# Low parts of theta and phi in the preparation: subtracted by GpSimd from fp32 copies that ScalarE makes, instead of by VectorE from PSUM

## The chip, the core and the metric

The kernel runs on one NeuronCore of a Trainium2 chip, as one program and one launch. A core has five engines, each with its own instruction stream: TensorE (PE; its weight loads are listed as PEld), VectorE (DVE), ScalarE (ACT), GpSimd (POOL) and SyncE (SP, which only issues DMAs here). They meet at semaphores. The metric is the device time of one execution in microseconds (us), the median over the runs.

## The reference

Four layers run one after the other over x of 8 x 128 x 64 x 64 (batch, channels, height, width). The change touches the first layer, an attention over the N = 4096 pixels of one image with 64 channels:

```
theta = einsum('kc,bcn->bkn', w_theta, x)      # 64 x 4096 for one image
phi   = einsum('kc,bcn->bkn', w_phi, x)
g     = einsum('kc,bcn->bkn', w_g, x)
attn  = softmax(einsum('bkn,bkm->bnm', theta, phi), axis=-1)
out   = einsum('ck,bkn->bcn', w_last, einsum('bnm,bkm->bkn', attn, g)) + x
```

The other layers are a dilated convolution with an FFT attention and gate, a convolution with separable up and down filters around a leaky ReLU, and a linear attention with two 1x1 convolutions. None of them is edited.

## The kernel before

The eight images are eight rounds of a hardware loop on every engine. A round is: the preparation of layer 0 (`prep`), its main loop over eight column blocks of 512 pixels (`blocks`), and the three other layers. TensorE multiplies in a rounded fp32 format (fp32r), so each operand is kept as a high part (rounded) and a low part (what the rounding took away). ThH and PhS[0:64] hold the high parts of theta and phi, ThL[0:64] and PhS[64:128] the low parts, PhA a second copy of phi's high part.

The preparation has eight steps k, one for each 512 columns of X. Its order is written out by hand in program order on each engine, and each engine follows its own list strictly. In one step:

- PE (L287 to L317) multiplies theta (L293) into bank k % 2, then runs two passes of the previous step's scores (`maxpass`, L324, for the row maximum), then phi (L302) into bank 2 or 5, then two more passes, then g (L312, four 128x64 products). The first pass waits (L297) until phi's low part of the step before is written (`phL_done`), because the pass streams that PhS block. The phi matmul stands behind these passes in PE's list.
- ACT (L707 to L715) copies theta's bank to ThH (L711), phi's bank to PhS (L713) and g's bank to gH (L715), which rounds them.
- DVE (L914 to L931) takes the maximum of each pass (L937), and subtracts the high part from the bank: ThL (L921), the lower half of PhS (L926), gL (L928).
- POOL (L1257 to L1275) sets constant rows, copies the first theta block to TA (L1269), copies PhS[0:64] to PhA (L1274) in each step, and clears the padding that the next layer reads. In the main loop it then makes every second low part PL of the exponentials (L1244).

After step 7 come the last four passes, the maxima (L942 to L947), the row of maxima (L331), and the main loop.

Of the kernel before, what the change touches and what calls it, by code (L numbers as in the profile page):

```python
# [16 lines left out]
CB = 64  # L17
BW = 512
# [4 lines left out]
NB = N // BW  # L23
# [36 lines left out]
def build(nc, T, out):  # L60
    f32, f32r = mybir.dt.float32, mybir.dt.float32r
    ALU, ACT, AX = mybir.AluOpType, mybir.ActivationFunctionType, mybir.AxisListType
    ctx = ExitStack()
    with ctx:
# [3 lines left out]
        def sem(name):  # L68
            return ctx.enter_context(nc.semaphore(name))
# [37 lines left out]
        def place(name, at, shape, dt=f32):  # L107
            size = -(-int(np.prod(shape[1:])) * 4 // 64) * 64
            assert at + size <= ARENA, name
            return nc.alloc_sbuf_tensor_at(name, shape, dt, offset=arena_at + at), at + size  # L110


        ThH, at = place("ThH", 0, [128, N], f32r)
        PhS, at = place("PhS", at, [128, N], f32r)
        ThL, at = place("ThL", at, [CB + 2, N], f32r)
        PhA, at = place("PhA", at, [CB + 2, N], f32r)
        TA, at = place("TA", at, [128, 2, BW], f32r)
        gH, at = place("gH", at, [128, MC, CB + 1], f32r)
        gL, at = place("gL", at, [128, MC, CB + 1], f32r)
        P, at = place("P", at, [128, 4, BW])  # L120
        PH, at = place("PH", at, [128, 4, BW], f32r)
        PL, at = place("PL", at, [128, 4, BW], f32r)
        Y, at = place("Y", at, [128, BW])
        rec, at = place("rec", at, [128, BW])
# [5 lines left out]


        pads_at = at
        PH1, at = place("PH1", pads_at, [128, HP1, HP1], f32r)
        PL1, _ = place("PL1", at, [128, HP1, HP1], f32r)
        PH2, at = place("PH2", pads_at, [128, HP2, HP2], f32r)
# [64 lines left out]
        thH_done, phH_done, thL_done, phL_done, phA_done, g_done = [sem(n) for n in ("thH_done", "phH_done", "thL_done", "phL_done", "phA_done", "g_done")]  # L200
        ta_ready, a_ready, a_used, mx_ready, row_ready, row_written = [sem(n) for n in ("ta_ready", "a_ready", "a_used", "mx_ready", "row_ready", "row_written")]
        s_ready, exp_done, ph_done, pl_even, pl_odd, pv_done, y_saved, z_ready, upd_ready, x1_done = [sem(n) for n in ("s_ready", "exp_done", "ph_done", "pl_even", "pl_odd", "pv_done", "y_saved", "z_ready", "upd_ready", "x1_done")]
        minus_set = sem("minus_set")
        f_padded = sem("f_padded")
        xr_padded, xg_padded = sem("xr_padded"), sem("xg_padded")
        mx_step, rec_ready, gh_done = sem("mx_step"), sem("rec_ready"), sem("gh_done")
# [20 lines left out]
        def plain(engine):  # L227
            engine.nop(nofuse=True)
# [56 lines left out]
        def _(pe):  # L285

            def prep(b):  # L287
                for k in range(NB):
                    xk = X[:, k * BW:(k + 1) * BW]
                    pe.wait_ge(x_in[k], (b + 1) * 16)  # L290
                    if k >= 2:
                        pe.wait_ge(thL_done, b * NB + (k - 1))
                    pe.matmul(bank[k % 2][:, :], wth2[:, :], xk, start=True, stop=True).then_inc(th_ready, 1)  # L293
                    if k == 1:
                        pe.wait_ge(ta_ready, b * NB + 1)
                    if k >= 1:
                        pe.wait_ge(phL_done, b * NB + k)  # L297
                        maxpass(b * NB, 0, 4 * k - 4)
                        maxpass(b * NB, 0, 4 * k - 3)
                    if k >= 2:  # L300
                        pe.wait_ge(phL_done, b * NB + (k - 1))
                    pe.matmul(bank[(2, 5)[k % 2]][:, :], wph2[:, :], xk, start=True, stop=True).then_inc(ph_ready, 1)  # L302
                    if k >= 1:
                        maxpass(b * NB, 0, 4 * k - 2)
                        maxpass(b * NB, 0, 4 * k - 1)
                    if k >= 2:
                        pe.wait_ge(g_done, b * NB + (k - 1))
                    else:

                        pe.wait_ge(t_done, b * NB + START)  # L310
                    for s in range(4):
                        last = pe.matmul(bank[6 + k % 2][:, s * CB:(s + 1) * CB], X[:, k * BW + s * 128:k * BW + (s + 1) * 128],  # L312
                                         wg[:, :], start=True, stop=True)
                    last.then_inc(g_ready, 1)
                pe.wait_ge(phL_done, (b + 1) * NB)
                for s in range(MC - 4, MC):
                    maxpass(b * NB, 0, s)  # L317
# [388 lines left out]
        def _(act):  # L706
            def prep(b):  # L707
                for k in range(NB):
                    ck = slice(k * BW, (k + 1) * BW)
                    act.wait_ge(th_ready, b * NB + (k + 1))  # L710
                    act.activation(ThH[:, ck], psS[k % 2][:, :], ACT.Copy).then_inc(thH_done, 1)  # L711
                    act.wait_ge(ph_ready, b * NB + (k + 1))
                    act.activation(PhS[:, ck], bank[(2, 5)[k % 2]][:, :], ACT.Copy).then_inc(phH_done, 1)  # L713
                    act.wait_ge(g_ready, b * NB + (k + 1))
                    act.activation(gH[:, 4 * k:4 * k + 4, 0:CB], bank[6 + k % 2][:, 0:4 * CB].rearrange("p (s k) -> p s k", s=4), ACT.Copy).then_inc(gh_done, 1)  # L715

# [196 lines left out]
        def _(v):  # L913
            def prep(b):  # L914
                for k in range(NB):
                    ck = slice(k * BW, (k + 1) * BW)
                    if k >= 1:
                        maximum(b * NB, 4 * k - 4)
                        maximum(b * NB, 4 * k - 3)
                    v.wait_ge(thH_done, b * NB + (k + 1))  # L920
                    v.tensor_tensor(ThL[0:CB, ck], bank[k % 2][0:CB, :], ThH[0:CB, ck].bitcast(f32), ALU.subtract).then_inc(thL_done, 1)  # L921
                    if k >= 1:
                        maximum(b * NB, 4 * k - 2)
                        maximum(b * NB, 4 * k - 1)
                    v.wait_ge(phH_done, b * NB + (k + 1))
                    v.tensor_tensor(PhS[CB:128, ck], bank[(2, 5)[k % 2]][CB:128, :], PhS[CB:128, ck].bitcast(f32), ALU.subtract).then_inc(phL_done, 1)  # L926
                    v.wait_ge(gh_done, b * NB + (k + 1))
                    v.tensor_tensor(gL[:, 4 * k:4 * k + 4, 0:CB], bank[6 + k % 2][:, 0:4 * CB].rearrange("p (s k) -> p s k", s=4),  # L928
                                    gH[:, 4 * k:4 * k + 4, 0:CB].bitcast(f32), ALU.subtract).then_inc(g_done, 1)
                for s in range(MC - 4, MC):  # L930
                    maximum(b * NB, s)  # L931
# [298 lines left out]
        def _(pool):  # L1230
# [26 lines left out]
            with pool.Fori(0, B) as b:  # L1257
# [9 lines left out]
                pool.wait_ge(thH_done, b * NB + 1)  # L1267
                plain(pool)
                pool.tensor_copy(TA[:, 0, :], ThH[:, 0:BW]).then_inc(ta_ready, 1)  # L1269
                for k in range(NB):  # L1270
                    ck = slice(k * BW, (k + 1) * BW)
                    pool.wait_ge(phH_done, b * NB + (k + 1))
                    plain(pool)
                    pool.tensor_copy(PhA[0:CB, ck], PhS[0:CB, ck]).then_inc(phA_done, 1)  # L1274
                plain(pool)  # L1275

                for q in range(2):
# [109 lines left out]
```

## Time and profile before

| | us |
|---|---|
| median of 3 runs | 7224.85 (7221.81 to 7225.02) |
| the profiled execution: its own time | 7214.21 |
| the profiled execution: span of its trace | 7212.4 |
| busy over the span: PE, DVE, ACT, POOL | 6785.0, 4128.1, 3944.8, 2054.2 |
| DVE L921 and L926, 64 instructions each | 673 and 695 ns each |
| mean granted clock of TensorE | 0.931 of full speed |

The profiled execution is one run, 10.6 us under the median of the timed ones. The eight rounds repeat about every 899 us and have the same stages, so one round stands for all but for its first microseconds. The preparation of the first round lies between 26.8 and about 70 us, that of the second between 925.5 and about 968 us. Busy times are shares of a stage with different limits in each; the clock is granted in two levels, 1.0 (2.4 GHz) and 0.5 (1.2 GHz).

### The profile page before, as it was taken

The page shows a single profiled execution, that of the slowest core. Times are in us where ns is not written, and L with a number is a line of the kernel's source. Part 1 is how long each engine was busy: PE and PEld are TensorE (multiplying, and loading weights), DVE is VectorE, ACT ScalarE, POOL GpSimd, SP SyncE. Part 2 cuts the span into 40 slices and gives each one's busy share as a digit, 9 for nine tenths or more (in the row PEclk, how much of TensorE's full clock was granted, in tenths as well). Part 3 has the DMA queues.
Part 4 walks back from the last instruction along what each step waited for, and adds up shares of the span by engine and source line. Part 5 has one row for each costly group of instructions (what it writes and reads, how often), then busy time and mean ns, then how long its engine had stood idle before and what let it go on. Part 6 is the DMA issues. An engine that isn't in the chain of part 4 may idle for free.

```text
span 7212.4 us, 126850 instructions
## 1 busy us (share of the span) xinstructions
PE 6785.0 (94%) x38616; PEld 5081.0 (70%) x38616; DVE 4128.1 (57%) x7684; ACT 3944.8 (55%) x7163; POOL 2054.2 (28%) x2404
## 2 busy tenths in 40 slices
PE   7999999999999999999999999999999999999999
PEld 4667956679566785667856678566785667856688
DVE  6743667436674366743667436774367743677435
ACT  5763367633676336753367533675336753367533
POOL 3430234302343023430234302343023430234302
PEclk9998899988999889998899989999899998999989
DMA  0000000000000000000000000000000000000000
GB/s 24 0 1 1 1 24 0 1 1 0 24 0 1 1 0 24 0 1 1 0 24 0 1 1 3 22 0 1 1 9 16 0 1 1 14 11 0 1 1 12
DMA packets 22756, 40.54 MB, mean 6 GB/s; under 512 B 3910, under 2 KB 5743, under 8 KB 22383
## 3 DMA queue, kind: packets, MB, share of 16 engines
q1 hardware_dynamic: 22383, 35.73, 1.5%
q8 instruction: 214, 3.51, 0.2%
q14 instruction: 159, 1.30, 0.1%
HBM read 18.94 MB, written 16.78 MB: 5 GB/s over the span
## 4 chain that ended last, share of the span: by engine, by line
PE 44%; issue 29%; POOL 19%; DVE 5%; ACT 2%; DMA 1%; POOLq 1%; SPq 0%; DVEq 0%; ACTq 0%
POOL PL L1244 18%; PE bank L512 6%; PE bank L620 4%; PE bank L592 4%; PE bank L390 3%; PE bank L421 2%; PE bank L487 2%; PE bank L631 2%; PE bank L404 2%; PE bank L497 2%; PE bank L498 2%; PE bank L572 1%; DVE mx L937 1%; PE bank L582 1%; PE bank L469 1%
## 5 line engine op out<-in xcount | busy, mean ns | idle before, releaser
L1244 POOL TENSOR_TENSOR PL<-P,PH 128x512 fp32r<-128x512 f32 x1024 | 1393.9, 1361 | 1805.8 <-ACT PH L747 1805.8
L937 DVE TENSOR_REDUCE mx<-bank 128x1 f32<-128x512 f32 x2048 | 1342.9, 683 | 351.8 <-PE bank L324 328.4
L738 ACT ACTIVATE P<-bank 128x512 f32<-128x512 f32 x2048 | 1215.2, 593 | 517.6 <-PE bank L337 489.9
L747 ACT ACTIVATE PH<-P 128x512 fp32r<-128x512 f32 x2048 | 1293.3, 631 | 61.3
L974 DVE TENSOR_TENSOR PL<-P,PH 128x512 fp32r<-128x512 f32 x1024 | 914.1, 893 | 561.9 <-ACT PH L747 554.6
L324 PE MATMUL bank<-PhS,TA 128*128 128x512 f32 x2048 | 785.6, 416 | 110.0 <-DVE mx L937 76.6
L336 PE MATMUL bank<-ThH,PhS 128*128 (+1 forms) x2048 | 824.1, 402 | 39.7 <-ACT P L738 33.5
L373 PE MATMUL bank<-PH,gH 128*65 128x512 f32 x2048 | 824.1, 402 | 21.3 <-POOL PL L1244 17.4
L337 PE MATMUL bank<-ThL,PhA 66*128 (+1 forms) x2048 | 820.1, 400 | 0.0
L375 PE MATMUL bank<-PL,gH 128*65 128x512 f32 x2048 | 809.8, 395 | 0.0
L374 PE MATMUL bank<-PH,gL 128*65 128x512 f32 x2048 | 809.4, 395 | 0.0
L324 PEld LDWEIGHTS bank<-PhS,TA 128*128 128x128 f32 x2048 | 385.8, 190 | 361.3 <-DVE mx L937 244.3
L336 PEld LDWEIGHTS bank<-ThH,PhS 128*128 128x128 f32 x2048 | 390.0, 190 | 272.2 <-ACT P L738 71.9
L337 PEld LDWEIGHTS bank<-ThL,PhA 66*128 66x128 f32 x2048 | 390.8, 191 | 87.8
L373 PEld LDWEIGHTS bank<-PH,gH 128*65 128x65 f32 x2048 | 280.7, 137 | 230.7 <-DVE PL L974 85.6
L375 PEld LDWEIGHTS bank<-PL,gH 128*65 128x65 f32 x2048 | 278.3, 136 | 197.2 <-issue 2.4
L374 PEld LDWEIGHTS bank<-PH,gL 128*65 128x65 f32 x2048 | 280.1, 137 | 162.4 <-issue 2.8
L1307 POOL CAST XgH<-XhH 66x132 fp32r x512 | 207.5, 405 | 553.9 <-PE bank L574 437.2
L841 ACT ACTIVATE S1H<-bank 66x276 fp32r<-66x276 f32 x512 | 203.3, 397 | 274.8 <-PE bank L574 274.8
L592 PE MATMUL bank<-dnw_sb,Yt 128*69 128x64 f32 x4096 | 346.3, 228 | 4.5 <-DVE Yt L1100 4.4
L592 PEld LDWEIGHTS bank<-dnw_sb,Yt 128*69 128x69 f32 x4096 | 311.6, 142 | 17.0 <-DVE Yt L1100 6.0
L512 PE MATMUL bank<-PH,w3H_sb 128*128 128x396 f32 x792 | 282.7, 357 | 26.2 <-DVE PL L1045 26.2
(235 smaller groups left out, 12233.5 us busy)
## 6 DMA issues: line engine op xcount, KB each, us to landing
X_sb<-x SPq DMA_DIRECT2D x64, 256.0 KB, 3.8
out<-oo SPq DMA_DIRECT2D x64, 256.0 KB, 2.9
w<-w SPq DMA_DIRECT2D x1, 576.0 KB
w<-w SPq DMA_DIRECT2D x1, 288.0 KB
wkv<-wkv SPq DMA_DIRECT2D x1, 128.0 KB
lnrow_sb<-lnrow SPq DMA_DIRECT2D x1, 128.0 KB
ident_sb<-ident SPq DMA_DIRECT2D x1, 64.0 KB
wth_sb<-wth SPq DMA_DIRECT2D x1, 64.0 KB
```

Source lines behind the costliest of these rows:

```text
L324: pe.matmul(psA[s % 2][:, :], TA[:, par, t * 128:(t + 1) * 128], PhS[:, k * BW:(k + 1) * BW], start=True, stop=True).then_inc(a_ready, 1)
L336: pe.matmul(psS[i % 2][:, :], PhS[:, i * 128:(i + 1) * 128], ThH[:, blk], start=True, stop=False)
L337: pe.matmul(psS[i % 2][:, :], PhA[:, i * 128:(i + 1) * 128], ThL[:, blk], start=False, stop=True).then_inc(s_ready, 1)
L373: pe.matmul(psY[par][0:CB + 1, :], gH[:, i, :], PH[:, i % 4, :], start=i == 0, stop=False)
L374: pe.matmul(psY[par][0:CB + 1, :], gL[:, i, :], PH[:, i % 4, :], start=False, stop=False)
L375: pe.matmul(psY[par][0:CB + 1, :], gH[:, i, :], PL[:, i % 4, :], start=False, stop=i == MC - 1).then_inc(pv_done, 1)
L592: last = pe.matmul(bank[6 + s][0:HK, (c * 2 + h) * W:(c * 2 + h + 1) * W], Yt[:, s, c * HU + h * HK:c * HU + (h + 1) * HK], dnw[:, :], sta ...
L738: act.activation(P[:, i % 4, :], psS[i % 2][:, :], ACT.Exp).then_inc(exp_done, 1)
L747: act.activation(PH[:, i % 4, :], P[:, i % 4, :], ACT.Copy).then_inc(ph_done, 1)
L937: v.reduce_max(mx8[:, t, k:k + 1], psA[s % 2][:, :], AX.X).then_inc(a_used, 1)
L974: v.tensor_tensor(PL[:, i % 4, :], P[:, i % 4, :], PH[:, i % 4, :].bitcast(f32), ALU.subtract).then_inc(pl_even, 1)
L1244: pool.tensor_tensor(PL[:, i % 4, :], P[:, i % 4, :], PH[:, i % 4, :].bitcast(f32), ALU.subtract).then_inc(pl_odd, 1)
```

## The change

ACT copies the unrounded theta (partitions 0 to 63) and the unrounded lower half of phi (partitions 64 to 127) from PSUM to fp32 tiles in SBUF, ThF and PhF, double buffered in the space of P and PH, which are not in use then. It also makes PhA, straight from the bank. POOL subtracts the high parts there, in place of DVE, and no longer copies PhA. PE waits for ACT's copies where it waited for the subtraction before it writes a bank again; the wait of the passes on `phL_done` stays.

```diff
--- before.py
+++ after.py
@@ -117,6 +117,7 @@
         TA, at = place("TA", at, [128, 2, BW], f32r)
         gH, at = place("gH", at, [128, MC, CB + 1], f32r)
         gL, at = place("gL", at, [128, MC, CB + 1], f32r)
+        p_at = at
         P, at = place("P", at, [128, 4, BW])
         PH, at = place("PH", at, [128, 4, BW], f32r)
         PL, at = place("PL", at, [128, 4, BW], f32r)
@@ -130,6 +131,8 @@
 
 
         pads_at = at
+        ThF, _ = place("ThF", p_at, [CB, 2, BW])
+        PhF, _ = place("PhF", p_at + 4 * BW * 2, [128, 2, BW])
         PH1, at = place("PH1", pads_at, [128, HP1, HP1], f32r)
         PL1, _ = place("PL1", at, [128, HP1, HP1], f32r)
         PH2, at = place("PH2", pads_at, [128, HP2, HP2], f32r)
@@ -200,7 +203,7 @@
         thH_done, phH_done, thL_done, phL_done, phA_done, g_done = [sem(n) for n in ("thH_done", "phH_done", "thL_done", "phL_done", "phA_done", "g_done")]
         ta_ready, a_ready, a_used, mx_ready, row_ready, row_written = [sem(n) for n in ("ta_ready", "a_ready", "a_used", "mx_ready", "row_ready", "row_written")]
         s_ready, exp_done, ph_done, pl_even, pl_odd, pv_done, y_saved, z_ready, upd_ready, x1_done = [sem(n) for n in ("s_ready", "exp_done", "ph_done", "pl_even", "pl_odd", "pv_done", "y_saved", "z_ready", "upd_ready", "x1_done")]
-        minus_set = sem("minus_set")
+        minus_set, thf_done, phf_done = sem("minus_set"), sem("thf_done"), sem("phf_done")
         f_padded = sem("f_padded")
         xr_padded, xg_padded = sem("xr_padded"), sem("xg_padded")
         mx_step, rec_ready, gh_done = sem("mx_step"), sem("rec_ready"), sem("gh_done")
@@ -289,7 +292,7 @@
                     xk = X[:, k * BW:(k + 1) * BW]
                     pe.wait_ge(x_in[k], (b + 1) * 16)
                     if k >= 2:
-                        pe.wait_ge(thL_done, b * NB + (k - 1))
+                        pe.wait_ge(thf_done, b * NB + (k - 1))
                     pe.matmul(bank[k % 2][:, :], wth2[:, :], xk, start=True, stop=True).then_inc(th_ready, 1)
                     if k == 1:
                         pe.wait_ge(ta_ready, b * NB + 1)
@@ -298,7 +301,7 @@
                         maxpass(b * NB, 0, 4 * k - 4)
                         maxpass(b * NB, 0, 4 * k - 3)
                     if k >= 2:
-                        pe.wait_ge(phL_done, b * NB + (k - 1))
+                        pe.wait_ge(phf_done, b * NB + (k - 1))
                     pe.matmul(bank[(2, 5)[k % 2]][:, :], wph2[:, :], xk, start=True, stop=True).then_inc(ph_ready, 1)
                     if k >= 1:
                         maxpass(b * NB, 0, 4 * k - 2)
@@ -709,8 +712,15 @@
                     ck = slice(k * BW, (k + 1) * BW)
                     act.wait_ge(th_ready, b * NB + (k + 1))
                     act.activation(ThH[:, ck], psS[k % 2][:, :], ACT.Copy).then_inc(thH_done, 1)
+                    if k >= 2:
+                        act.wait_ge(thL_done, b * NB + (k - 1))
+                    act.activation(ThF[:, k % 2, :], psS[k % 2][0:CB, :], ACT.Copy).then_inc(thf_done, 1)
                     act.wait_ge(ph_ready, b * NB + (k + 1))
                     act.activation(PhS[:, ck], bank[(2, 5)[k % 2]][:, :], ACT.Copy).then_inc(phH_done, 1)
+                    act.activation(PhA[0:CB, ck], bank[(2, 5)[k % 2]][0:CB, :], ACT.Copy).then_inc(phA_done, 1)
+                    if k >= 2:
+                        act.wait_ge(phL_done, b * NB + (k - 1))
+                    act.activation(PhF[CB:128, k % 2, :], bank[(2, 5)[k % 2]][CB:128, :], ACT.Copy).then_inc(phf_done, 1)
                     act.wait_ge(g_ready, b * NB + (k + 1))
                     act.activation(gH[:, 4 * k:4 * k + 4, 0:CB], bank[6 + k % 2][:, 0:4 * CB].rearrange("p (s k) -> p s k", s=4), ACT.Copy).then_inc(gh_done, 1)
 
@@ -917,13 +927,9 @@
                     if k >= 1:
                         maximum(b * NB, 4 * k - 4)
                         maximum(b * NB, 4 * k - 3)
-                    v.wait_ge(thH_done, b * NB + (k + 1))
-                    v.tensor_tensor(ThL[0:CB, ck], bank[k % 2][0:CB, :], ThH[0:CB, ck].bitcast(f32), ALU.subtract).then_inc(thL_done, 1)
                     if k >= 1:
                         maximum(b * NB, 4 * k - 2)
                         maximum(b * NB, 4 * k - 1)
-                    v.wait_ge(phH_done, b * NB + (k + 1))
-                    v.tensor_tensor(PhS[CB:128, ck], bank[(2, 5)[k % 2]][CB:128, :], PhS[CB:128, ck].bitcast(f32), ALU.subtract).then_inc(phL_done, 1)
                     v.wait_ge(gh_done, b * NB + (k + 1))
                     v.tensor_tensor(gL[:, 4 * k:4 * k + 4, 0:CB], bank[6 + k % 2][:, 0:4 * CB].rearrange("p (s k) -> p s k", s=4),
                                     gH[:, 4 * k:4 * k + 4, 0:CB].bitcast(f32), ALU.subtract).then_inc(g_done, 1)
@@ -1267,11 +1273,16 @@
                 pool.wait_ge(thH_done, b * NB + 1)
                 plain(pool)
                 pool.tensor_copy(TA[:, 0, :], ThH[:, 0:BW]).then_inc(ta_ready, 1)
+                pool.wait_ge(ta_ready, b * NB + 1)
                 for k in range(NB):
                     ck = slice(k * BW, (k + 1) * BW)
-                    pool.wait_ge(phH_done, b * NB + (k + 1))
+                    pool.wait_ge(thf_done, b * NB + (k + 1))
                     plain(pool)
-                    pool.tensor_copy(PhA[0:CB, ck], PhS[0:CB, ck]).then_inc(phA_done, 1)
+                    pool.tensor_tensor(ThL[0:CB, ck], ThF[:, k % 2, :], ThH[0:CB, ck].bitcast(f32), ALU.subtract).then_inc(thL_done, 1)
+                    pool.wait_ge(phf_done, b * NB + (k + 1))
+                    plain(pool)
+                    pool.tensor_tensor(PhS[CB:128, ck], PhF[CB:128, k % 2, :], PhS[CB:128, ck].bitcast(f32), ALU.subtract).then_inc(phL_done, 1)
+                pool.wait_ge(phL_done, (b + 1) * NB)
                 plain(pool)
 
                 for q in range(2):
```

On ACT, in the third step of the preparation, this stood (names as in the program; "bank" is PSUM):

```order
L710 REGISTER_ALU
L711 ACTIVATE ThH<-bank 128x512
L713 ACTIVATE PhS<-bank 128x512
L715 ACTIVATE gH<-bank 128x4x64
L710 REGISTER_ALU
```

and on ACT, in the same step, this stands now:

```order
L713 REGISTER_ALU
L714 ACTIVATE ThH<-bank 128x512
L717 ACTIVATE ThF<-bank 64x512
L719 ACTIVATE PhS<-bank 128x512
L720 ACTIVATE PhA<-bank 64x512
L723 ACTIVATE PhF<-bank 64x512
L725 ACTIVATE gH<-bank 128x4x64
L713 REGISTER_ALU
```

PhF, which POOL's subtraction reads, is the third copy behind phi's matmul; the copy that DVE's subtraction read was the first.

On POOL, at the head of the preparation, this stood:

```order
L1267 REGISTER_ALU
L1269 COPY TA<-ThH 128x512
L1274 COPY PhA<-PhS 64x512
L1272 REGISTER_ALU
L1274 COPY PhA<-PhS 64x512
```

and on POOL, at the same place, this stands now:

```order
L1273 REGISTER_ALU
L1275 COPY TA<-ThH 128x512
L1281 ISA
L1281 TENSOR_TENSOR ThL<-ThF,ThH 64x512
L1284 TENSOR_TENSOR PhS<-PhF,PhS 64x512
```

An ISA row now stands between the copy to TA and the first subtraction. Further on, on POOL, where the main loop begins, this stood:

```order
L1254 MEMSET PL_67 128x64x3 x2
L1243 ISA
L1244 ISA
L1244 TENSOR_TENSOR PL<-P,PH 128x512
L1243 REGISTER_ALU
```

and on POOL, at the same place, this stands now:

```order
L1260 MEMSET PL_69 128x64x3 x2
L1249 ISA
L1250 TENSOR_TENSOR PL<-P,PH 128x512
L1249 REGISTER_ALU
L1250 TENSOR_TENSOR PL<-P,PH 128x512
```

The second of two ISA rows (L1244) has gone from here: it stood ahead of the round's first TENSOR_TENSOR on POOL, and that one is now L1281, at the head of the preparation.

## Rows read from the trace of the kernel before

**Rows 1.** Stages: length, PE, PEld, DVE, ACT, POOL busy (count), clock, DMA share, GB/s.

```profile
936.00:962.00 26.00, 22.73 (x93) 12.70 (x92) 24.60 (x42) 8.87 (x17) 5.27 (x14) 1.00 0.00 1
962.00:966.00 4.00, 2.00 (x4) 0.65 (x4) 3.47 (x9) 0.00 (x0) 0.12 (x1) 0.67 0.00 0
966.00:971.00 5.00, 4.11 (x13) 2.32 (x14) 0.43 (x1) 1.48 (x3) 0.00 (x0) 0.50 0.00 0
```

**Rows 2.** Timeline, one step of the preparation: start, us, instruction, idle before, releaser.

```profile
37.01 0.73 PE L324 MATMUL bank<-PhS,TA 128*128 128x512 f32 x2 [0.34 <-DVE PhS L926]
37.58 1.02 PE L302 MATMUL bank<-X_sb,wph_sb 128*128 128x512 f32 x2
38.63 0.60 ACT L713 ACTIVATE PhS<-bank 128x512 fp32r<-128x512 f32 x1 [1.32 <-PE bank L302]
39.36 0.61 POOL L1274 CAST PhA<-PhS 64x512 fp32r<-64x512 f32 x1 [3.86 <-ACT PhS L713]
40.07 1.08 PE L293 MATMUL bank<-X_sb,wth_sb 128*128 128x512 f32 x2
40.65 0.69 DVE L926 TENSOR_TENSOR PhS<-bank,PhS 64x512 fp32r<-64x512 f32 x1
41.47 0.72 PE L324 MATMUL bank<-PhS,TA 128*128 128x512 f32 x2 [0.33 <-DVE PhS L926]
```

**Rows 3.** Groups by line, DVE, 36 to 62 us: the two removed subtractions.

```profile
L926 DVE TENSOR_TENSOR PhS<-bank,PhS 64x512 fp32r<-64x512 f32 x6 | 4.2, 695 | 0.2
L921 DVE TENSOR_TENSOR ThL<-bank,ThH 64x512 fp32r<-64x512 f32 x6 | 4.0, 673 | 0.0
```

**Rows 4.** Timeline of ACT in the main loop: a PSUM copy between neighbours.

```profile
123.25 0.59 ACT L730 ACTIVATE Y<-bank 65x512 f32<-65x512 f32 x1 [1.27 <-PE bank L375]
123.74 0.62 ACT L747 ACTIVATE PH<-P 128x512 fp32r<-128x512 f32 x1
124.26 0.58 ACT L738 ACTIVATE P<-bank 128x512 f32<-128x512 f32 x1
```

**Rows 5.** One line's instructions on POOL: ns min/median/max, first to last start, forms.

```profile
L1244 POOL TENSOR_TENSOR PL<-P,PH x1024: 1269/1292/1804, 74.5 to 6761.3; 128x512 fp32r<-128x512 f32 x171
L1244 POOLq MODIFY_POOL_CONFIG  x16: 5/7/8, 64.0 to 6354.1; - x16
...
L1274 POOL CAST PhA<-PhS x64: 607/607/608, 31.3 to 6351.8; 64x512 fp32r<-64x512 f32 x64
```

**Rows 6.** Timeline of POOL: first TENSOR_TENSOR of the first and of the last round.

```profile
74.46 1.28 POOL L1244 TENSOR_TENSOR PL<-P,PH 128x512 fp32r<-128x512 f32 x1 [10.43 <-ACT PH L747]
...
6364.32 1.28 POOL L1244 TENSOR_TENSOR PL<-P,PH 128x512 fp32r<-128x512 f32 x1 [10.15 <-ACT PH L747]
```

**Rows 7.** Timeline, heads of the preparation in rounds 1, 2 and 8.

```profile
29.61 0.61 POOL L1269 CAST TA<-ThH 128x512 fp32r<-128x512 f32 x1 [23.47 <-ACT ThH L711]
30.58 0.60 ACT L713 ACTIVATE PhS<-bank 128x512 fp32r<-128x512 f32 x1 [1.11 <-PE bank L302]
32.25 1.02 PE L324 MATMUL bank<-PhS,TA 128*128 128x512 f32 x2
...
929.10 0.61 POOL L1269 CAST TA<-ThH 128x512 fp32r<-128x512 f32 x1 [3.02 <-ACT ThH L711]
930.55 0.83 PE L324 MATMUL bank<-PhS,TA 128*128 128x512 f32 x2
...
6319.19 0.61 POOL L1269 CAST TA<-ThH 128x512 fp32r<-128x512 f32 x1 [2.79 <-ACT ThH L711]
6320.16 0.60 ACT L713 ACTIVATE PhS<-bank 128x512 fp32r<-128x512 f32 x1 [1.11 <-PE bank L302]
6322.40 1.03 PE L324 MATMUL bank<-PhS,TA 128*128 128x512 f32 x2
```

**Rows 8.** Timeline of PE, first round: projections of step 0 at the lower clock.

```profile
26.77 2.07 PE L293 MATMUL bank<-X_sb,wth_sb 128*128 128x512 f32 x2 [26.77 <-DVE wkvc_sb L1217]
28.63 1.92 PE L302 MATMUL bank<-X_sb,wph_sb 128*128 128x512 f32 x2
```

## The prediction

> **What bounds the kernel now.** I read the table of stages first. In the preparation, from 936 to 962 us, DVE is busy 24.60 of 26 us, PE 22.73, ACT 8.87 and POOL 5.27, and TensorE's clock is granted in full [rows 1]. So DVE looks like the limit and ACT and POOL like free hands. That is a share of busy time, though, and the change also lengthens a chain from engine to engine; so I read one step in the timeline, from first pass to first pass [rows 2]. It lasts 41.47 - 37.01 = 4.46 us, and its end is a wait of PE: the pass at 41.47 sat idle until DVE had written phi's low part (L926). There are seven such steps in each of eight rounds, 56 in all.
>
> The reader is to see in that step where the slack lies. Phi's matmul starts 0.57 us after the first pass, ACT starts its copy 1.05 us later, and that copy ends at 39.23. DVE takes it up only at 40.65, because it works off maxima and theta's subtraction first; 1.42 us of the step are this queue on DVE. If DVE were free, the chain would take 0.57 + 1.05 + 0.60 + 0.69 and two handovers.
>
> Then I looked at POOL's lines and at the heads of the rounds, since POOL is where work arrives [rows 5 to 7].
>
> **What it removes.** Two DVE subtractions of 0.673 and 0.695 us in each step [rows 3], 1.37 us, and POOL's 0.607 us copy to PhA [rows 5]. With them gone, DVE's queue no longer ends the step; what is late next is the new chain.
>
> **The new chain of a step.** PE's list is not altered: the passes stand ahead of the next phi matmul and still wait for phi's low part. Behind a phi matmul ACT now makes three copies (PhS, PhA, PhF), then POOL subtracts. Term by term:
> - first pass to phi's matmul 37.58 - 37.01 = 0.57 us, matmul to ACT's start 38.63 - 37.58 = 1.05 us [rows 2];
> - three copies back to back. Neighbours on ACT that don't wait for each other start 0.49 and 0.52 us apart, and one lasts 0.59 us [rows 4]: 0.50 + 0.50 + 0.59 = 1.59 us;
> - ACT to POOL 39.36 - 39.23 = 0.13 us [rows 2];
> - POOL's subtraction of 64x512 with two fp32 inputs. The trace has it for 128x512: median 1.292, lowest 1.269, highest 1.804 us [rows 5]. A 64x512 copy takes 607 ns [rows 5] and a 128x512 copy 0.61 us [rows 7], so half the partitions is not half the time; I take 1.29 us;
> - POOL to PE as DVE to PE, 41.47 - 41.34 = 0.13 us [rows 2].
>
> The sum is 4.76 us, 0.30 us more than now: 56 x 0.30 = 17 us. The other lists have room: ACT has five copies of 0.5 and one of g, about 3 us a step; POOL two subtractions, 2.6 us; DVE 24.60 / 26 x 4.46 - 1.37 = 2.85 us. With the shortest subtraction the loop gains 0.28 us a step (16 us); with the longest, 0.81 us (45 us).
>
> The long subtractions occur in the main loop, where DVE subtracts between two SBUF tiles beside POOL. The Trainium skill (SBUF — State Buffer, section "SBUF: two separate sides") says that GpSimd and a DVE instruction with two SBUF inputs exclude each other for a whole instruction; what is left to DVE in the preparation reads PSUM, with one SBUF input at most. By that rule the 17 us stand, without it 45 us could; no row here shows POOL subtracting beside maxima alone.
>
> ACT's longer list also stands ahead of theta's copies, but theta of the next step is issued before the wait and has time. PE's wait for a free bank is now on ACT's copy, which comes earlier than the subtraction did: no cost, since the passes' wait stands in front.
>
> **The head of a round.** Step 0 has no queue on DVE to hide the new chain. There is a second matter. Each round, POOL runs a pair of MODIFY_POOL_CONFIG (16 rows) ahead of its first TENSOR_TENSOR [rows 5]. Now that pair runs at 64.0 us, and the first subtraction starts at 74.46 when ACT releases it, after 10.43 us idle; in the last round the two are at 6354.1 and 6364.32 [rows 5, 6]. Whatever the pair sets in motion is over by then, so it costs between nothing and 10.2 us, all under cover. The first TENSOR_TENSOR is now theta's subtraction at the head, so the pair (the ISA row of L1244, now at L1281) moves there, behind the copy to TA, and its cover is gone: queued behind it are both first subtractions, and behind these PE's first pass. Neither bound has a row near it, so I take the middle, 5.1 us.
>
> First pass after = end of TA + 5.1 + 2 x 1.29 + 0.13, from [rows 7]: round 2, 929.71 + 7.81 = 937.52 against 930.55, +7.0; round 1, 38.03 against 32.25, +5.8; round 8, 6327.61 against 6322.40, +5.2. Rounds 3 to 7 have round 2's pattern, where ACT copies phi right behind theta. Together 6 x 7.0 + 5.8 + 5.2 = 53 us. With the pair at nothing: round 2 is 929.71 + 2.71 = 932.42, +1.9; rounds 1 and 8 hang on PhF (end of PhS + 1.0 + 1.55): +1.5 and +0.9; 14 us in all. With 10.2 us: 53 + 8 x 5.1 = 94 us.
>
> The Trainium skill (GPSIMD Engine Reference, section "Instruction dispatch") says that the first call to a freshly loaded GpSimd kernel pays about 6 us, measured as 5.95, behind MODIFY_POOL_CONFIG and with no instruction to see. That lies inside the trace's bounds; by it the head is 53 + 8 x 0.85 = 60 us and the whole 7317 us. The trace cannot say whether each round's pair pays it.
>
> **The clock.** PE then stands about 7 us at each head. After the present preparation, where PE is busy only 2.00 of 4 us, the granted clock reads 0.67 and then 0.50 [rows 1]; so I expect the lower level after the stall. Theta's and phi's matmuls take 2.07 and 1.92 us at 1.2 GHz [rows 8] and 1.08 and 1.02 us at 2.4 GHz [rows 2]: 1.9 us for a step. I count one such step in each round, 15 us; none would be 0, three 45 us.
>
> **Sum.** 17 + 53 + 15 = 85 us. On the profiled execution's own time that is 7214.21 + 85 = 7299 us; the median of the runs lies 10.6 us higher, so the median after is forecast at 7310 us, 1.2% slower. The rest of a round follows the preparation and moves with it; I see nothing that takes the delay back.
>
> **The rivals.**
> - The pair costs nothing where it stands now (nothing is loaded again, or it overlaps the copy). Then 17 + 14 and no stall long enough for the clock: 31 us, 7256 us. For it: the rows themselves last 5 to 8 ns [rows 5]. Against it: only that nothing shows it.
> - Dearer in all: the pair at its upper bound and three steps at the lower clock: 17 + 94 + 45 = 156 us, 7381 us. The clock was granted in full in the present preparation with PE at 22.73 of 26 us [rows 1], and the new steps are only 7% longer; so I hold a low clock through the whole preparation unlikely.
> - Not slower: POOL does half the partitions in half the time, 0.65 us, and the pair is free. The chain is then 4.12 us, below PE's own list (first pass to the end of theta, 40.07 + 1.08 - 37.01 = 4.14 us [rows 2]); a step shrinks by 0.32 us, 18 us in all, and the heads cost 14 - 8 x 0.64 = 9 us: 7216 us. It decides at a subtraction of 0.99 us, where the chain equals today's 4.46 us. Against it stand the two copies of equal length.
>
> **How the numbers follow.** Forecast 0.62, free pair 0.18, dearer 0.12, not slower 0.08. The free pair's time is well inside "slower", by 31 us. What a measurement of this kernel can tell from no change is about 0.2%, 14 us. The last case splits: 0.03 faster, 0.05 within; slower has 0.92. The range leaves out the last case, the edge of the free pair below and most of the dearer case above: 7252 to 7352 us, which is the forecast with the pair from nothing to 10.2 us.
>
> **What would show it.** After, the pair's rows stand on POOL right behind the copy to TA, and the first TENSOR_TENSOR of a round starts some 5 us after that copy ends, with PE idle meanwhile and the clock low behind it. First pass to first pass is 4.76 us, PE's wait there is for POOL, DVE is busy about 2.9 us a step, and ACT's three copies stand 0.5 us apart. Steps at 4.46 us or less, a first subtraction that starts as TA's copy ends, or a subtraction near 0.65 us would make the forecast wrong.

## The result, and the profile after

The changed kernel takes 7261.5 us (median of 5 runs, 7253.7 to 7265.9) beside 7223.6 us of the kernel before (5 runs, 7220.9 to 7225.0): a ratio of 1.0051 with a 95% interval of 1.0037 to 1.0066, or 38 us (27 to 48) slower. The prediction said 7310 us: the sign was right, the size more than twice too large.

First the stage that [rows 1] showed, in the timeline by windows of the kernel after (length, busy time of PE, PEld, DVE, ACT and POOL with counts, granted clock, DMA share, GB/s):

```profile
936.00:962.00 26.00, 21.91 (x79) 13.22 (x80) 15.01 (x25) 15.55 (x31) 12.86 (x11) 0.87 0.00 1
```

DVE fell from 24.60 to 15.01 us; the load is now spread evenly over DVE, ACT and POOL, and PE is busy a little less. The window is one of time and not of steps: in this trace it begins with the end of round 2's head and a slow first step, hence the granted clock of 0.87. No engine is busy throughout, and yet the stage is longer. So the reader turns to the chain: one step of the preparation, the counterpart of [rows 2] (start, us, instruction, idle before it and its releaser):

```profile
38.69 0.72 PE L327 MATMUL bank<-PhS,TA 128*128 128x512 f32 x2 [0.71 <-POOL PhS L1284]
39.25 1.02 PE L305 MATMUL bank<-X_sb,wph_sb 128*128 128x512 f32 x2
40.30 0.60 ACT L719 ACTIVATE PhS<-bank 128x512 fp32r<-128x512 f32 x1 [1.22 <-PE bank L305]
40.80 0.58 ACT L720 ACTIVATE PhA<-bank 64x512 fp32r<-64x512 f32 x1
41.40 0.59 ACT L723 ACTIVATE PhF<-bank 64x512 f32<-64x512 f32 x1
42.13 1.26 POOL L1284 TENSOR_TENSOR PhS<-PhF,PhS 64x512 fp32r<-64x512 f32 x1 [1.64 <-ACT PhF L723]
43.53 0.73 PE L327 MATMUL bank<-PhS,TA 128*128 128x512 f32 x2 [0.71 <-POOL PhS L1284]
```

From pass to pass it is 43.53 - 38.69 = 4.84 us, against 4.46 us before, and PE's wait of 0.71 us at the end is for POOL. The 0.38 us more (0.39 in the mean of 48 steps) are a chain that is longer, not an engine that is full. PE's idle time ahead of the passes that phi's low part ended, over the whole span (us, times), was this before, and is this after:

```profile
  DVE PhS L926: 29.7, 59
```

```profile
  POOL PhS L1284: 60.3, 61
```

It has doubled.

Then the pair of MODIFY_POOL_CONFIG, on which most of the forecast rested. Its rows and those of the two subtractions (ns min/median/max, first to last start), the counterpart of [rows 5], and POOL at the heads of rounds 1 and 2 in the timeline, the counterpart of [rows 7]:

```profile
L1281 POOL TENSOR_TENSOR ThL<-ThF,ThH x64: 1254/1263/1276, 30.4 to 6398.3; 64x512 fp32r<-64x512 f32 x64
L1281 POOLq MODIFY_POOL_CONFIG  x16: 11/11/11, 30.2 to 6365.1; - x16
...
L1284 POOL TENSOR_TENSOR PhS<-PhF,PhS x64: 1259/1263/1273, 32.5 to 6401.2; 64x512 fp32r<-64x512 f32 x64
```

```profile
29.66 0.61 POOL L1275 CAST TA<-ThH 128x512 fp32r<-128x512 f32 x1 [23.51 <-ACT ThH L714]
30.44 1.26 POOL L1281 TENSOR_TENSOR ThL<-ThF,ThH 64x512 fp32r<-64x512 f32 x1 [0.17 <-POOL TA L1275]
...
934.18 0.61 POOL L1275 CAST TA<-ThH 128x512 fp32r<-128x512 f32 x1 [3.86 <-ACT ThH L714]
934.96 1.25 POOL L1281 TENSOR_TENSOR ThL<-ThF,ThH 64x512 fp32r<-64x512 f32 x1 [0.17 <-POOL TA L1275]
936.29 1.27 POOL L1284 TENSOR_TENSOR PhS<-PhF,PhS 64x512 fp32r<-64x512 f32 x1
937.70 1.19 PE L327 MATMUL bank<-PhS,TA 128*128 128x512 f32 x2 [2.50 <-POOL PhS L1284]
```

The pair stands where the prediction put it, behind the copy to TA, but the first subtraction starts 0.17 us after that copy, in the first round as in the second, and not 5 us. At the head of round 2 PE stands 2.50 us, not 7. What the clock does there is in the windows of round 1's first step, round 2's first and round 2's second:

```profile
33.87:38.69 4.82, 4.05 (x16) 2.22 (x17) 3.00 (x5) 3.29 (x8) 2.52 (x2) 1.00 0.00 0
...
937.70:943.88 6.18, 6.18 (x17) 4.19 (x17) 2.95 (x5) 2.05 (x4) 2.48 (x2) 0.50 0.00 0
943.88:948.73 4.85, 4.39 (x18) 2.30 (x16) 3.05 (x6) 3.49 (x7) 2.35 (x2) 1.00 0.00 0
```

Round 2's first step runs wholly at 1.2 GHz (0.50) behind the stall of 2.50 us and takes 6.18 us; the second is back at 2.4 GHz (1.00). In rounds 2, 3, 4, 5 and 7, with stalls of 2.50, 1.44, 2.88, 3.09 and 3.08 us ahead of the first pass, the first step took 6.00 to 6.18 us, at a mean granted clock of 0.50 to 0.75; in rounds 1, 6 and 8, with 0.54, 1.08 and 0.38 us, it took 4.82 or 4.83.

**Where the time went.** The sums of the eight rounds, each worked out from the starts of matmuls in the two timelines (first theta matmul, first pass, fifth pass, 29th pass, first scores of the main loop). They are of one trace per kernel, here and in the table of the experiments:

| part of the preparation | before | after | difference |
|---|---|---|---|
| head: first theta matmul to first pass | 48.2 | 61.2 | +13.0 |
| first step: first to fifth pass | 36.6 | 45.1 | +8.5 |
| the other 48 steps | 214.2 (4.46 each) | 233.1 (4.86 each) | +18.9 |
| 29th pass to first scores | 54.8 | 54.1 | -0.7 |
| sum | 353.8 | 393.5 | +39.7 |

The 39.7 us of the preparation account for the 38 us of the medians. The two profiled executions are further apart, 7265.86 - 7214.21 = 51.7 us, since the one before lies 9 us under its median of these five runs and the one after 4 us over its own. The 12 us outside the preparation are within the scatter: the eleven traces behind this text spend between 6846 and 6871 us there (before 6859, after 6871), in no order that follows the edits.

### The profile page after: what moved, and what is told of

Same layout as the page of the kernel before. It is cut to its first block, busy times and chain, and to the rows that moved or that the text cites. A ratio compares the mean times of both kernels' runs of the same rounds, so it can differ in the third digit from the quotient of the medians.

```text
span 7264.0 us, 127058 instructions
## 1 busy us (share of the span) xinstructions
PE 6804.7 (94%) x38616; PEld 5099.4 (70%) x38616; DVE 4050.6 (56%) x7556; ACT 4043.7 (56%) x7355; POOL 2179.3 (30%) x2468
## 4 chain that ended last, share of the span: by engine, by line
PE 44%; issue 28%; POOL 20%; DVE 3%; ACT 3%; DMA 1%; POOLq 1%; SPq 0%; DVEq 0%; ACTq 0%
POOL PL L1250 18%; PE bank L515 6%; PE bank L623 4%; PE bank L595 4%; PE bank L393 3%; PE bank L424 2%; PE bank L634 2%; PE bank L490 2%; PE bank L407 2%; PE bank L500 2%; PE bank L501 2%; PE bank L575 1%; PE bank L585 1%; PE bank L472 1%; POOL PhS L1284 1%
## 5 line engine op out<-in xcount | busy, mean ns | idle before, releaser
L980 DVE TENSOR_TENSOR PL<-P,PH 128x512 fp32r<-128x512 f32 x1024 | 914.1, 893 | 561.4 <-ACT PH L757 554.1
L339 PE MATMUL bank<-ThH,PhS 128*128 (+1 forms) x2048 | 824.1, 402 | 39.7 <-ACT P L748 33.5
L623 PE MATMUL bank<-dnm_sb,Z 69*128 69x64 f32 x2048 | 308.1, 325 | 4.1 <-DVE Z L1111 4.1
```

The source lines that it names most:

```text
L339: pe.matmul(psS[i % 2][:, :], PhS[:, i * 128:(i + 1) * 128], ThH[:, blk], start=True, stop=False)
L980: v.tensor_tensor(PL[:, i % 4, :], P[:, i % 4, :], PH[:, i % 4, :].bitcast(f32), ALU.subtract).then_inc(pl_even, 1)
```

## The experiments

Theory A: the chain phi's matmul, ACT, POOL, first pass sets the step, and with the longer heads makes the loss. Its rivals: B, the amount of work put on ACT and POOL; C, the pair of MODIFY_POOL_CONFIG at the head. Beside the measured time stands the ratio to the kernel before, measured beside it, which is what is compared (its median there was 7219.8 us in the first four, 7216.0 in the next three, 7222.9 in the last two).

| kernel | time, us | ratio (95%) | a step of the 48, us | eight heads | eight first steps | preparation |
|---|---|---|---|---|---|---|
| before | | 1 | 4.46 | 48.2 | 36.6 | 353.8 |
| after | 7261.5 | 1.0051 (1.0037 to 1.0066) | 4.86 | 61.2 | 45.1 | 393.5 |
| e1_phf_first | 7223.7 | 1.0010 (1.0001 to 1.0019) | 4.38 | 54.5 | 35.8 | 354.7 |
| e2_theta_only | 7190.8 | 0.9970 (0.9958 to 0.9981) | 4.00 | 46.4 | 32.8 | 324.6 |
| e3_phi_only | 7259.5 | 1.0059 (1.0045 to 1.0073) | 4.88 | 64.7 | 44.6 | 398.4 |
| e4_phi_ahead | 7233.8 | 1.0021 (1.0012 to 1.0031) | 4.61 | 60.7 | 40.2 | 376.1 |
| e5_pair_early | 7248.6 | 1.0049 (1.0035 to 1.0063) | 4.84 | 58.9 | 42.9 | 389.5 |
| e6_busy_head | 7248.5 | 1.0046 (1.0032 to 1.0060) | 4.85 | 63.4 | 39.6 | 392.0 |
| e7_whole_phf | 7241.0 | 1.0041 (1.0027 to 1.0054) | 4.71 | 58.7 | 42.3 | 381.5 |
| e8_phi_first_dve | 7197.7 | 0.9963 (0.9950 to 0.9977) | 4.26 | 46.4 | 34.2 | 340.1 |
| e9_whole_first | 7220.8 | 1.0001 (0.9992 to 1.0010) | 4.25 | 55.6 | 39.4 | 352.3 |

**e1_phf_first.** The order of two ACT copies; PE's wait before it writes phi's bank again goes with the copy that is now the last (`phA_done` in place of `phf_done`).

```diff
-        pe.wait_ge(phf_done, b * NB + (k - 1))
+        pe.wait_ge(phA_done, b * NB + (k - 1))
...
-    act.activation(PhA[0:CB, ck], bank[...][0:CB, :], ACT.Copy).then_inc(phA_done, 1)
     if k >= 2:
         act.wait_ge(phL_done, b * NB + (k - 1))
     act.activation(PhF[CB:128, k % 2, :], bank[...][CB:128, :], ACT.Copy).then_inc(phf_done, 1)
+    act.activation(PhA[0:CB, ck], bank[...][0:CB, :], ACT.Copy).then_inc(phA_done, 1)
```

> ACT's copies behind phi's matmul change places: PhF, on which POOL's subtraction hangs, now comes ahead of PhA; nothing else differs from the changed kernel (phi's bank is given back with PhA, the last of the three). Theory A (the chain phi's matmul, ACT, POOL, first pass sets the step, 4.84 us): PhF starts and ends 0.60 us earlier, the step falls to about 4.24 us and the heads by 0.6 us each: 56 x 0.60 + 8 x 0.6 = 38 us less than the changed kernel, about 7223 us, level with the kernel before. Theory B (the added amount of work on ACT and POOL, or their contention, sets it): the same work in another order, no change, 7261 us. Theory C (a round's head with the POOL config pair costs the 38 us): no change, 7261 us.

Measured: 7223.7 us, a ratio of 1.0010. In the timeline the chain has one copy less ahead of POOL:

```profile
37.43 0.73 PE L327 MATMUL bank<-PhS,TA 128*128 128x512 f32 x2 [0.25 <-POOL PhS L1284]
...
39.05 0.60 ACT L719 ACTIVATE PhS<-bank 128x512 fp32r<-128x512 f32 x1 [0.76 <-PE bank L305]
39.68 0.59 ACT L722 ACTIVATE PhF<-bank 64x512 f32<-64x512 f32 x1
40.29 0.59 ACT L723 ACTIVATE PhA<-bank 64x512 fp32r<-64x512 f32 x1
40.41 1.26 POOL L1284 TENSOR_TENSOR PhS<-PhF,PhS 64x512 fp32r<-64x512 f32 x1 [0.72 <-ACT PhF L722]
...
41.80 0.49 PE L327 MATMUL bank<-PhS,TA 128*128 128x512 f32 x1 [0.23 <-POOL PhS L1284]
```

With every instruction of the change still there, nearly the whole loss is gone; B and C fall. The step is 4.37 us and not 4.24: PhF begins 0.63 us behind PhS, where PhA had begun 0.50 us behind it. What the shorter steps give back against the kernel before, the heads take, 54.5 us against 48.2.

**e2_theta_only and e3_phi_only.** The two halves of the change apart. In e2 the phi lines are those of before (DVE's L926, POOL's copy to PhA); in e3 the theta lines are (DVE's L921).

> Theta's half of the change alone: ACT copies theta unrounded and POOL subtracts it; phi's low part stays with DVE from the bank and PhA with POOL's copy, as in the kernel before. The pair of MODIFY_POOL_CONFIG moves to the head as in the changed kernel, but PE's first pass does not wait for it. Theory A: theta's part is not on the chain of a step, DVE loses 0.67 us of queue ahead of phi's subtraction, and the step falls from 4.46 us to PE's own list, about 4.15 us: 56 x 0.31 = 17 us less than the kernel before, about 7206 us. Theory B (added work on ACT and POOL costs by itself, about half of the 38 us for half of the change): about 7243 us. Theory C (the pair): 7221 us or above, since POOL's copies to PhA stand behind it and are due only at the end.

> Phi's half of the change alone: ACT makes PhS, PhA and PhF and POOL subtracts phi's low part; theta's low part stays with DVE from the bank. Theory A: the chain of a step is that of the changed kernel, 4.84 us, and only the head is shorter, since no theta subtraction stands ahead on POOL (up to 1 us a round): 7253 to 7262 us, slower than the kernel before by 30 us or more. Theory B (by amount of work): about half the loss, 7243 us. Theory C (the pair, still at the head ahead of the first pass): 7261 us.

Measured: e2 0.9970, faster than both kernels; e3 1.0059, as slow as the whole change. So theta's half gains and phi's half loses. Of e2, DVE and the passes in one step, of e3 the passes of two:

```profile
36.91 0.73 PE L327 MATMUL bank<-PhS,TA 128*128 128x512 f32 x2
37.45 2.61 DVE L941 TENSOR_REDUCE mx<-bank 128x1 f32<-128x512 f32 x4 [0.21 <-PE bank L327]
40.09 0.69 DVE L930 TENSOR_TENSOR PhS<-bank,PhS 64x512 fp32r<-64x512 f32 x1
40.91 0.49 PE L327 MATMUL bank<-PhS,TA 128*128 128x512 f32 x1
```

```profile
38.45 0.72 PE L327 MATMUL bank<-PhS,TA 128*128 128x512 f32 x2 [0.73 <-POOL PhS L1280]
43.29 0.73 PE L327 MATMUL bank<-PhS,TA 128*128 128x512 f32 x2 [0.71 <-POOL PhS L1280]
```

In e2 the four maxima stand without a gap, phi's subtraction follows 0.03 us behind, and the next pass 0.13 us behind that: 0.54 + 2.61 + 0.03 + 0.69 + 0.13 = 4.00 us. It is still DVE that ends the step, though PE's row shows no wait. That is under the 4.14 us that the prediction took for PE's own list, whose end had been read from a modelled end of a matmul. e3's step has DVE's theta back and is as long as the changed kernel's. Its heads were to be shorter and are not, 64.7 us against 61.2.

**e4_phi_ahead.** PE's list in the changed kernel: phi's matmul ahead of the wait.

```diff
-    if k >= 1:
-        pe.wait_ge(phL_done, b * NB + k)
-        maxpass(b * NB, 0, 4 * k - 4)
-        maxpass(b * NB, 0, 4 * k - 3)
     if k >= 2:
         pe.wait_ge(phf_done, b * NB + (k - 1))
     pe.matmul(bank[...][:, :], wph2[:, :], xk, ...).then_inc(ph_ready, 1)
     if k >= 1:
+        pe.wait_ge(phL_done, b * NB + k)
+        maxpass(b * NB, 0, 4 * k - 4)
+        maxpass(b * NB, 0, 4 * k - 3)
         maxpass(b * NB, 0, 4 * k - 2)
```

> The changed kernel with PE's list altered: phi's matmul of the next block is issued ahead of the wait for phi's low part and of the first two passes, no longer behind them. Theory A: the chain ACT, POOL then starts a step earlier and runs beside the passes; the step falls to PE's own list, 4.15 to 4.25 us, in 56 steps, 33 to 39 us less, and PE does phi's matmul in the stall of the head: about 7217 to 7228 us. Theory B (amount of work on ACT and POOL): POOL's 2 x 1.26 us and ACT's 3 us a step do not change, so no change, 7261 us. Theory C (the pair): no change, 7261 us.

Measured: 1.0021, so 15 us slower than before where theory A had it level. B and C allow no gain at all, and some 22 us of the loss went; but the step is 4.61 us, not 4.2:

```profile
37.65 1.03 PE L326 MATMUL bank<-PhS,TA 128*128 128x512 f32 x2
39.23 1.09 PE L326 MATMUL bank<-PhS,TA 128*128 128x512 f32 x2 [0.55 <-DVE mx L942]
```

The third pass needs the bank that the first maximum frees. Phi's matmul between the second and third pass had filled that time; moved away, it leaves PE idle for 0.55 us. A wait went and another took its place.

**e5_pair_early.** A 2x4 subtraction among the memsets at the head, so that the pair runs there.

```diff
+    pool.tensor_tensor(ThL[CB:CB + 2, 0:4], PhA[CB:CB + 2, 0:4].bitcast(f32), PhA[CB:CB + 2, 0:4].bitcast(f32), ALU.subtract).then_inc(pair_set, 1)
+    pool.wait_ge(pair_set, b + 1)
+    plain(pool)
     pool.memset(gH[:, :, CB:CB + 1].bitcast(f32), 1.0)
```

> The changed kernel with one more POOL instruction: a subtraction of 2x4 elements among the memsets at the head of a round, before POOL waits for theta. It is now the first TENSOR_TENSOR of the round, so the pair of MODIFY_POOL_CONFIG stands there, where POOL has time, and no longer behind the copy to TA; all later subtractions follow without it. Theory P (the pair delays the first subtraction by some 5 us a round, as the prediction took it): the first pass of a round comes up to 5 us earlier, 8 x 5 = 40 us less than the changed kernel, about 7221 us. Theory A (the pair costs at most the 0.17 us seen in the trace of the changed kernel): 8 x 0.17 = 1.4 us at most, 7259 to 7262 us.

Measured: 1.0049 beside 1.0051. The pair has moved (first start 5.8 us instead of 30.2), and the small subtraction behind it takes its 194 ns in every round; the gap behind the copy to TA is the same without the pair:

```profile
L1271 POOLq MODIFY_POOL_CONFIG  x16: 1/1/1, 5.8 to 6341.0; - x16
L1271 POOL TENSOR_TENSOR ThL<-PhA x8: 193/194/194, 6.0 to 6341.2; 2x4 fp32r<-2x4 f32 x8
```

```profile
931.56 0.61 POOL L1278 CAST TA<-ThH 128x512 fp32r<-128x512 f32 x1 [2.08 <-ACT ThH L714]
932.34 1.25 POOL L1284 TENSOR_TENSOR ThL<-ThF,ThH 64x512 fp32r<-64x512 f32 x1 [0.17 <-POOL TA L1278]
```

So the 0.17 us belong to the wait behind the copy, and the pair's price is nothing that these rows show.

**e6_busy_head.** Two more matmuls in PE's stall at the head of the changed kernel.

```diff
     if k == 1:
+        for _ in range(2):
+            pe.matmul(psA[0][:, :], wth2[:, :], xk, start=True, stop=True)
         pe.wait_ge(ta_ready, b * NB + 1)
```

> The changed kernel with two more matmuls on PE in each round, of the form of theta's, in the stall of about 2.5 us ahead of the round's first pass; they write the bank of the first pass, which overwrites it, so the output is unchanged. Theory K (the stall lowers the granted clock, and that makes the first step 6.0 to 6.2 us instead of 4.82 in five of eight rounds): PE has next to no stall left, every first step takes 4.82 to 4.84 us, the sum over the rounds falls from 45.1 to 38.6 us, 6.5 us less, about 7255 us. Theory S (the first step is longer for another reason, the start of the chain itself): first steps stay at 6.0 to 6.2 us in most rounds, 7261 us. If the two matmuls run at the lower clock (2.07 us each) they end after POOL does and push the first pass back by up to 1.6 us a round: up to 13 us more.

Measured: the first steps are 4.82 us in six rounds, 5.52 and 5.14 in two, 39.6 us in all instead of 45.1. Round 2, with the added matmuls (L299) ahead of the first pass and the window of its first step:

```profile
931.88 1.88 PE L299 MATMUL bank<-X_sb,wth_sb 128*128 128x512 f32 x4
934.82 0.70 PE L329 MATMUL bank<-PhS,TA 128*128 128x512 f32 x2 [1.07 <-POOL PhS L1286]
```

```profile
934.82:939.64 4.82, 4.03 (x16) 2.22 (x17) 3.00 (x5) 2.73 (x6) 2.47 (x2) 1.00 0.00 0
```

The stall is 1.07 us, the clock stays at 2.4 GHz, and the step has the 4.82 us of the rounds with a short stall, as theory K has it. The other two rounds are less clean. Round 4 still stalled for 2.41 us, and its 5.52 us have a mean granted clock of 0.69. Round 6 did not stall; its whole head of 9.52 us ran at 0.50, and its 5.14 us at 1.00 are not explained by the clock. As a mending it brings nothing that can be told: the heads are 2.2 us and the stretches behind the last step 2.3 us longer in this profile, and the ratio is 1.0046. Why the latter are longer isn't settled.

**e7_whole_phf.** One size.

```diff
-    act.activation(PhF[CB:128, k % 2, :], bank[...][CB:128, :], ACT.Copy).then_inc(phf_done, 1)
+    act.activation(PhF[:, k % 2, :], bank[...][:, :], ACT.Copy).then_inc(phf_done, 1)
```

> The changed kernel with one size altered: ACT copies the whole bank of phi to PhF, 128 partitions from partition 0 on, in place of the upper 64. The lower half is read by no one. Theory H (an ACT copy that begins at another partition than the one before it starts 0.60 us behind it, and 0.50 us if both begin at the same): PhA to PhF becomes 0.50 us, the step falls from 4.84 to about 4.74 us, and 64 x 0.10 = 6 us go, about 7255 us. Theory N (the 0.60 us belong to the third copy in a row or to the f32 output type): step and time unchanged, 4.84 us and 7261 us.

Measured: 1.0041, a step of 4.71 us. ACT in one step of the timeline:

```profile
34.96 0.60 ACT L719 ACTIVATE PhS<-bank 128x512 fp32r<-128x512 f32 x1 [1.87 <-PE bank L305]
35.45 0.58 ACT L720 ACTIVATE PhA<-bank 64x512 fp32r<-64x512 f32 x1
35.93 0.58 ACT L723 ACTIVATE PhF<-bank 128x512 f32<-128x512 f32 x1
```

Copying twice as much is quicker by 0.12 us: PhF follows PhA after 0.48 us instead of 0.60. Theory H holds, and N falls: PhF is still the third copy and f32. ACT's wait for `phL_done` still stands ahead of PhF too, so it isn't the cause, and neither are 64 partitions as such, since PhA, 64 from partition 0 on, starts 0.49 us behind PhS. Two copies in a row that both begin at partition 64 were not run. The step shows the gain; in the ratio, 1.0041 beside 1.0051, it is within the intervals. The Trainium skill (ScalarE: Activation LUTs, section "What ACT_TABLE_LOAD costs") says that back-to-back ACTIVATEs overlap by about 93 ns; the trace agrees where both begin at partition 0 (0.58 us long, 0.48 us apart), and disagrees where the second begins at partition 64 (0.58 long, 0.60 apart).

**e8_phi_first_dve.** The kernel before, with theta's subtraction behind phi's on DVE; nothing else.

> The kernel before with one alteration: on DVE, theta's subtraction is issued behind phi's, no longer ahead of two maxima; nothing goes to ACT or POOL. It asks what theta's place in DVE's queue costs, against its amount of work. Theory Q (the place: phi's subtraction, on which the first pass hangs, comes 0.67 us earlier in DVE's queue, and theta's runs in the gap of 0.57 us and more before the next maximum): the step falls from 4.46 us to DVE's list of about 4.2 us: 56 x 0.25 = 14 us less, about 0.998 of the kernel before. Theory W (the amount: DVE's list stays the bound, and theta's subtraction pushes the maxima back by as much as it gave): the step stays at 4.4 to 4.46 us, no change.

Measured: 0.9963, and 4.26 us a step. Phi's subtraction, the pass that it releases, and theta's (L926) and g's (L928) between it and the next maxima:

```profile
39.73 0.69 DVE L924 TENSOR_TENSOR PhS<-bank,PhS 64x512 fp32r<-64x512 f32 x1
...
40.45 0.68 DVE L926 TENSOR_TENSOR ThL<-bank,ThH 64x512 fp32r<-64x512 f32 x1
40.55 0.72 PE L324 MATMUL bank<-PhS,TA 128*128 128x512 f32 x2
...
41.06 0.41 DVE L928 TENSOR_TENSOR gL<-bank,gH 128x256 fp32r<-128x256 f32 x1
...
41.39 2.56 DVE L937 TENSOR_REDUCE mx<-bank 128x1 f32<-128x512 f32 x4
```

So place alone is worth 0.20 of the 0.46 us that e2 takes off a step. The whole-run ratio, 27 us (17 to 36), is larger than the 13.7 us of the preparation. Where the rest is stays open: outside the preparation the traces of e8 and of the kernel before take 6858 and 6859 us. Runs of one kernel lie 10 us apart, so which of e2 and e8 is quicker can't be told from their ratios (by the preparation it is e2, 324.6 us against 340.1).

**e9_whole_first.** e1 and e7 together: both mendings of the chain.

> The changed kernel with both mendings of its chain: PhF ahead of PhA, and PhF copied whole, 128 partitions from partition 0 on. Theory A: the chain of a step is 0.57 + 1.05 + 0.49 + 0.58 + 0.13 + 1.26 + 0.13 = 4.21 us, 0.25 us under the kernel before in 56 steps, 14 us less, and the heads stay some 4 to 6 us above it: 8 to 10 us less than the kernel before, a ratio of about 0.999. Rival (POOL's subtraction in place of DVE's costs something of its own beside the chain): level with the step of PhF first alone, 4.37 us, a ratio of 1.001 or above.

Measured: 1.0001. The steps are as theory A has them, 4.25 us, but no time is gained on the kernel before: in four rounds the first step ran at the lower clock for all or some of its length (5.15 to 6.12 us instead of 4.22), 5.6 us in all, and the heads are 7.3 us longer than before. With theta on POOL in both, phi by POOL, even mended, has a preparation of 352.3 us, and phi by DVE (e2) one of 324.6.

## Why the prediction missed its size

- **DVE's queue no longer ends the step, the new chain does**: right. PE's wait is for POOL in the rows above, e1 and e7 shorten the step by shortening the chain, and e3 shows that it is phi's part alone.
- **The chain, 4.76 us**: 4.84 us. POOL's subtraction of 64 partitions, taken as 1.29 us, is 1.26 us; so half the partitions are not half the time, and the rival "not slower", which needed 0.99 us, has no ground. The step missed in ACT's copies, all put 0.50 us apart: PhF is 0.60 us behind PhA. The prediction's 17 us became 18.9 us in the 48 steps and 1.9 us in the eight first ones, where the clock is left out.
- **No long subtractions**: right. In the preparation they lie between 1254 and 1276 ns, while the trace of after has up to 1804 ns in the main loop. All 152 of its 1024 subtractions there that last over 1.4 us overlap a subtraction of DVE between two SBUF tiles (L980); DVE's work in the preparation reads PSUM. The Trainium skill (SBUF — State Buffer, section "SBUF: two separate sides"), by which GpSimd and a DVE instruction with two SBUF inputs exclude each other, agrees with both.
- **The pair at 5.1 us a round, 53 us for the heads**: this is the step that failed. The heads grew by 13.0 us, within 1 us of the 14 us given for the pair at nothing; that it is so close is partly chance, since the single heads grew by between 0.4 and 3.2 us. In round 2 the first pass comes 2.91 us after the end of the copy to TA instead of 0.84, and POOL's two subtractions fill that time (934.96 to 937.56) without one of the pair's; the other 1.2 us of that head lie ahead of the copy's end. The sentence at fault is "Neither bound has a row near it, so I take the middle": the upper bound, 10.2 us, was only the time in which POOL had nothing to do in the kernel before, no sign of a cost, and the rows nearest to the pair were its own, 5 to 8 ns [rows 5]. The Trainium skill (GPSIMD Engine Reference, section "Instruction dispatch") has about 6 us for the first call to a freshly loaded kernel behind MODIFY_POOL_CONFIG; no round of this case shows it, the first included: 0.17 us with the pair and 0.17 us without.
- **The clock, 15 us**: it fell behind a stall as forecast, but the forecast had that from a stall of 7 us, and the stalls were 1.44 to 3.09 us. The size was off. It fell in five rounds instead of eight, and a first step at 1.2 GHz is 1.2 to 1.4 us longer, not 1.9: (6.18 + 6.00 + 6.16 + 6.17 + 6.17) - 5 x 4.82 = 6.6 us. The 1.9 us were the slower theta and phi matmuls together, but theta's doesn't stand in the chain. In round 2's first step the first pass to phi's matmul takes 0.99 us instead of 0.56 and from there to ACT's copy 1.95 instead of 1.05, 1.3 us more in all; ACT's and POOL's part keeps its length. That [rows 8] ran at the lower clock doesn't show in their own stretch, whose granted clock reads 1.00; but in round 2 of the changed kernel the same two matmuls take 2.07 and 1.92 us at 0.50.
- **The rest of a round takes nothing back**: right, 39.7 us in the preparation and 38 us in the medians.
- **The rival "free pair", 7256 us**: its pair was right. Its time is 6 us under the measured one: its step was too short, and it left out the clock, since it held the stalls too short for that.
- **The range, 7252 to 7352 us**: the measured time lies in it, near its lower end, and that is no credit to the forecast. The range was said to be the forecast with the pair from nothing to 10.2 us; with the pair at nothing and the other terms kept the sum is 7310 - 39 = 7271 us, and 7256 us without the clock. 7252 us follows from neither.

With the measured sizes the prediction's sum reads 18.9 + 1.9 for the chain, 13.0 for the heads, 6.6 for the clock and -0.7 at the end: 39.7 us. Beside the pair, the errors in the chain (3.8 us too little) and in the clock (8.4 us too much) partly cancel.

## What to carry to other kernels

Before an operation is moved off the busiest engine, ask whether the next step hangs on its result. On theta's it did not: its subtraction only stood ahead of phi's in DVE's queue, and taking it out of there (to POOL, or only behind phi's) gained 0.3 to 0.4%. On phi's it did, and three ACT copies and a slower POOL cost more than the queue that they avoided. Where several results leave one engine, issue first the one on which the next engine hangs. And a cost that no row shows is not the middle between nothing and the idle time that could hide it: such idle time bounds it, and is no evidence for it.

## What the runs showed of the hardware

- An ACT copy of 0.58 us starts 0.48 to 0.50 us behind the one before it if both begin at partition 0, and 0.60 to 0.63 us behind where the partition at which they begin differs (PhA to PhF 0.60, PhS to PhF 0.63, PhF to PhA 0.61 us). Copying all 128 partitions from partition 0 on made it 0.48 (PhA to PhF in e7, PhF to PhA in e9).
- POOL subtracts 64x512 in 1.263 us (median of 64), against 1.293 us for 128x512 in the main loop of the same trace.
- The pair of MODIFY_POOL_CONFIG ahead of a round's first TENSOR_TENSOR delayed nothing that can be seen.
- TensorE fell to 1.2 GHz for all or part of one step of about 6 us behind stalls of 1.44 to 3.09 us at the head, and not behind those of 0.38 to 1.08 us, in the trace of after. Other traces draw no such line: in e1 a stall of 1.74 us had a first step at full speed behind it. And there is a second way to a slow first step: in round 3 of e5 (a stall of 0.53 us) and round 4 of e9 (none) the granted clock stood at 0.50 through the whole head and rose only in the course of that step.
